# One vision-transformer block on one core: attention features of two images in three blocks of 128, new orders on all engines

## The chip, the cores and the metric

The kernel runs on one core of one Trainium2 chip. The metric is device time in microseconds (us). The kernel before took 706.57 us, the median of 3 runs (703.64 to 708.98).

## The reference

The input is 64 images of 224x224x3, read as 14x14 patches of 16x16, so there are 196 tokens of 768 pixels per image. Three layers follow, each added to a running `h` of 196 tokens by 192 features:

```python
h = tok(x) = patches @ W + b                       # 768 -> 192
# attention, on layernorm(h): 12 heads of 16 features
z = softmax(W_A^T x_ln, over tokens)               # one weight per head and token
out[i] = sum_j z[(j - i) % 196] / 196 * V[j]       # circular correlation over tokens, V = x_ln @ W_V
h = h + out @ W_proj + b_proj
# soft mixture of 8 experts with 4 slots each, on layernorm(h), rows scaled to length 1
logits = Xn @ slots;  D = softmax over tokens;  C = softmax over the 32 slots
h = h + C @ up(gelu(down(D^T Xn)))
```

## The kernel before

**Attention by transform.** The circular correlation is done in the frequency domain. For each image the 196 normalized tokens are folded into sums and differences of two halves of 98 (`halves_sums`, on GpSimd, called POOL in the profile). `forward` multiplies them with a cosine and sine table; the result, `spec`, has features on partitions and 2 x 98 = 196 frequencies along a row. Features are in two blocks of 96 (`CH`), so a tensor of one image is 96 partitions by 2 x 196 = 392. `heads`, `turn_heads`, `head_tokens`, `turn_soft`, `head_coefs` make the softmax weights of the heads and their spectrum (`coef`). `values` multiplies the spectrum with W_V. `products` (VectorE, called DVE) and `spectra_sums` (POOL) multiply it with `coef`. `inverse` goes back to tokens, features on partitions again; `project` multiplies with W_proj. The bias of the projection rides along as a 97th row of W_proj against a row of ones. `residual` adds `h` and takes the statistics of the next layernorm.

**Two-part products.** `values`, `inverse` and `project` use a reduced 4-byte type (fp32r) in two parts: a value is split into `hi` (rounded, made on ScalarE, called ACT) and `lo` (the rest, made by a subtraction). `mm_parts` makes each product from three matmuls: hi*hi, hi*lo, lo*hi. So `values` has 2 token halves x 2 feature blocks x 3 = 12 matmuls per image, `inverse` 2 x 2 x 3 = 12, `project` 12. The other matmuls are plain fp32, and one of them is two instructions in the trace.

**Steps.** Four images are a quad; 16 quads. The order of each engine's work is written out by hand in a function `step(s)` per engine, run for s = -1 to 17. Step s holds the attention of quad s, the transforms of quad s+1, the mixture of experts of quad s-1, and up to seven tiles of the patch embedding (`turn` on DVE, `embed` on TensorE, called PE, `rows` on DVE). There are 98 tiles of 128 tokens. 17 come before the steps; steps -1 to 3 and 7 to 10 have seven each, step 4 six, steps 5, 6 and 11 four, later ones none. Steps 12 to 15 run three dummy tiles on PE instead (`keep_warm`). Engines meet through semaphores: each function begins with its `wait_ge` and ends with a `then_inc`. PE, DVE, ACT and POOL each work strictly in the order of their `step`.

**What the steps of the prediction touch.** On PE: `forward`, `values`, `inverse`, `project` per image, `mm_parts`, `combine`, `turn_soft`, `head_coefs`, `logits`, `turn_logits`, `turn_combine` (L975 to L1159) and `step` (L1161). On ACT: `spectra` (two copies per image, L510, L511), `mixed` (L547), `soft_turned`, `logits_copy`, `unit`. On DVE: `products`, `u_low` (L749), `mixed_low` (L755), `combine_norm` (L811 to L815), `unit_moments`, `unit_scale`, `split_weights` (L840, L843). On POOL: `spectra_low` (L442), `spectra_sums` (L449), `rstd` (L425), `roots` (L454). Weights arrive at the start by DMAs on ACT's queue: `pack` (all small tables), W_V and W_proj; `split_weights` waits for them. The eight PSUM banks: one for the embedding, two (`A`) for the transforms and heads, one each for values (`V`), inverse (`I`), projection (`J`), two (`F`) for the experts.

Of the kernel before, what the change touches and what calls it, by code (L numbers as in the profile page):

```python
# [19 lines left out]
HALF = TOK // 2  # L20
QTR = HALF // 2
DIM = 192
CH = DIM // 2
PIX = PATCH * COLORS
# [24 lines left out]
def tables():  # L49
# [29 lines left out]
    for n in range(NE):  # L79
# [9 lines left out]
          ("mask", 128, 2 * SLOTS), ("one", 128, 1), ("w_a", CH, 64), ("slots", CH, 2 * SLOTS), ("scale", CH, 1),  # L89
# [12 lines left out]
def laid_out(W):  # L102
# [4 lines left out]
    w_a = np.zeros((CH, 2, 32), np.float32)  # L107
    w_a[:, :, 0:HEADS] = split(W["L0_attn_W_A"])
# [4 lines left out]
    for n in range(NE):  # L113
# [6 lines left out]
             "one": t["one"], "w_a": w_a, "slots": split(W["L0_ffn_slot_params"].reshape(DIM, SLOTS)),  # L120
# [6 lines left out]
    w_p = np.zeros((CH + 1, 2, DIM), np.float32)  # L127
    w_p[0:CH] = split(W["L0_attn_W_proj"])
    w_p[CH, 1] = W["L0_attn_b_proj"]
    w_tok = W["L0_tok_W"].reshape(4, KQ, BLK, DIM).transpose(0, 2, 1, 3).reshape(128, KQ, DIM)  # L130
    return {"pack": pack, "w_v": split(W["L0_attn_W_V"]), "w_p": w_p, "w_tok": w_tok}
# [39 lines left out]
def build(nc, x, tok_b, pack, w_v_in, w_p_in, w_tok_in, out):  # L171
    ctx = ExitStack()
    with ctx:
# [24 lines left out]
        w_a = const("w_a", "p (s h) -> p s h", s=2)  # L198
# [7 lines left out]
        w_v_parts = sb_parts("w_v", [CH, 2, DIM])  # L206
        w_p_parts = sb_parts("w_p", [CH + 1, 2, DIM])
# [17 lines left out]
        sumdif = [sb(f"sumdif{i}", [HALF, 2, DIM]) for i in range(QI)]  # L225
        spec = [sb(f"spec{i}", [CH, 2, TOK]) for i in range(QI)]
        spec_parts = [sb_parts(f"spec{i}", [CH, 2, TOK]) for i in range(QI)]
# [10 lines left out]
        u_parts = [sb_parts(f"u_spec{i}", [HALF, 2, DIM]) for i in range(2)]  # L238
        mix_parts = [sb_parts(f"mix_t{i}", [CH + 1, 2, TOK]) for i in range(2)]
# [19 lines left out]
        w_v = xn[0:CH, 0, :, :]  # L259
        w_p = xn[0:CH + 1, 1, :, :]  # L260

        bank = [ctx.enter_context(nc.psum_tensor(f"bank{i}", [128, 512], F32)) for i in range(8)]
        HB, A, V, I, J, F = bank[0], bank[1:3], bank[3], bank[4], bank[5], bank[6:8]
        Y = (V, I, F[0], F[1])
# [4 lines left out]
        s_zero = sem("s_zero")  # L269
# [13 lines left out]
        s_sd = sem("s_sd")  # L283
        s_A = sem("s_A")
# [58 lines left out]
        N_FIRST, N_CONST = 32, 48  # L343
# [14 lines left out]
        def move_h(engine, quad, g, halves_c=(0, 1)):  # L358

            src = first_rows if g == 0 else h_rows[g % 2]  # L360
            done = s_h[quad % 3] if g == LAST[quad] else s_he[g % 2]
            for i, c, at, r0, count in PIECES[quad][g]:
                if c in halves_c:
                    engine.dma_start(h[quad % 3][at * GRID:(at + count) * GRID, c, i, :],
                                     src[r0:r0 + count, :, :]).then_inc(done, 16)

# [55 lines left out]
        def _(pool):  # L422
# [5 lines left out]
            def halves_sums(k, i):  # L428
                b = k * QI + i
                pool.wait_ge(s_xln, b + 1)  # L430
                after(pool, s_A, b - 3)
                a = xln[i]
                nc.gpsimd.tensor_tensor(sumdif[i][:, 0, :], a[:, 0, :], a[:, 1, :], ALU.add)  # L433
                nc.gpsimd.tensor_tensor(sumdif[i][:, 1, :], a[:, 0, :], a[:, 1, :],  # L434
                                        ALU.subtract).then_inc(s_sd, 1)

            def spectra_low(k, i):
                b = k * QI + i
                pool.wait_ge(s_spec, b + 1)
                after(pool, s_B, b - 3)  # L440
                hi, lo = spec_parts[i]
                nc.gpsimd.tensor_tensor(lo[:, :, :], spec[i][:, :, :], hi[:, :, :].bitcast(F32),  # L442
                                        ALU.subtract).then_inc(s_spec_lo, 1)
# [8 lines left out]
            def roots(k):  # L452
                pool.wait_ge(s_var2, k + 1)
                nc.gpsimd.tensor_tensor(sm2[:, 5:7, :, :], sm2[:, 2:4, :, :], halves[0:HALF, :, :, :],  # L454
                                        ALU.pow).then_inc(s_root, 1)

            def step(s):
# [6 lines left out]
                on(spectra_low, s, 2)  # L464
                on(spectra_sums, s, 1)
                on(spectra_low, s, 3)
                on(rstd, s + 1)
                on(spectra_sums, s, 2)
                on(halves_sums, s + 1, 0)
                on(halves_sums, s + 1, 1)  # L470
                on(spectra_sums, s, 3)
                on(halves_sums, s + 1, 2)
                on(halves_sums, s + 1, 3)
                on(spectra_low, s + 1, 0)
                on(spectra_low, s + 1, 1)
                on(roots, s)
# [4 lines left out]
            nc.gpsimd.memset(mix_parts[0][0][CH:CH + 1, :, :].bitcast(F32), 1.0)  # L481
            nc.gpsimd.memset(mix_parts[1][0][CH:CH + 1, :, :].bitcast(F32), 1.0).then_inc(s_zero, 1)
            pool.wait_ge(s_zero, 1)
# [3 lines left out]
            for s in range(-1, QUADS):  # L487
# [3 lines left out]
        def _(act):  # L491
# [12 lines left out]
            def spectra(k, i):  # L504
                b = k * QI + i
                act.wait_ge(s_A, b + 1)
                after(act, s_B, b - 3)
                after(act, s_spec_lo, b - 3)
                src = two_halves(A[i % 2], CH, TOK)
                nc.scalar.copy(spec[i][:, :, :], src)  # L510
                nc.scalar.copy(spec_parts[i][0][:, :, :], src).then_inc(s_spec, 1)  # L511

            def heads_evac(k):
                act.wait_ge(s_zp, 5 * k + 1)
                nc.scalar.copy(zh[:, :], A[0][:, 0:TOK]).then_inc(s_zh, 1)

            def heads_turned(k):
                act.wait_ge(s_zp, 5 * k + 2)
                nc.scalar.copy(zh_t[:, :, :], two_halves(A[1], HALF, 128)).then_inc(s_zht, 1)

            def heads_exp(k):
                act.wait_ge(s_zmax, k + 1)
                nc.scalar.activation(z_e[:, :], A[0][:, 0:TOK], ACT.Exp, bias=z_m[:, 0:1],
                                     accum_out=z_m[:, 1:2]).then_inc(s_zexp, 1)

            def soft_turned(k):
                act.wait_ge(s_zp, 5 * k + 4)
                nc.scalar.copy(z_t[:, :, :], two_halves(A[1], HALF, 128)).then_inc(s_zt, 1)

            def coefs(k):  # L530
                act.wait_ge(s_zp, 5 * k + 5)
                after(act, s_v, QI * k)
                c = A[0][0:HALF, 0:3 * QI * HEADS].rearrange("p (k b h) -> p k b h", k=3, b=QI)
# [3 lines left out]
            def u_high(k, i):  # L537
                b = k * QI + i
                act.wait_ge(s_u, b + 1)
                after(act, s_E, b - 1)  # L540
                nc.scalar.copy(u_parts[i % 2][0][:, :, :], u_spec[i % 2][:, :, :]).then_inc(s_u_hi, 1)

            def mixed(k, i):
                b = k * QI + i
                act.wait_ge(s_E, b + 1)
                after(act, s_D, b - 1)
                nc.scalar.copy(mix_parts[i % 2][0][0:CH, :, :], two_halves(I, CH, TOK)).then_inc(s_mix, 1)  # L547

            def unit(k, i):
                b = k * QI + i  # L550
                if i == 0:
                    act.wait_ge(s_unit, k + 1)
                    after(act, s_XS, k)
# [47 lines left out]
            def step(s):  # L601
# [4 lines left out]

                on(soft_turned, s)
                on(unit, s - 1, 0)
                on(coefs, s)
                on(unit, s - 1, 1)  # L610
                on(unit, s - 1, 2)
                on(unit_evac, s - 1, 0)
                on(unit, s - 1, 3)
                on(unit_evac, s - 1, 1)
                on(u_high, s, 0)
                on(unit_evac, s - 1, 2)
                on(unit_evac, s - 1, 3)
                on(logits_copy, s - 1)
                on(u_high, s, 1)
                on(mixed, s, 0)  # L620
                on(dispatch_exp, s - 1)
                on(dispatch_evac, s - 1)
                on(normed, s + 1, 0)
                on(normed, s + 1, 1)
                on(u_high, s, 2)
                on(combine_exp, s - 1)
                on(mixed, s, 1)
                on(normed, s + 1, 2)
                on(normed, s + 1, 3)
# [12 lines left out]
                on(heads_turned, s + 1)
                on(heads_exp, s + 1)
# [7 lines left out]
            act.dma_start(w_v, w_v_in).then_inc(s_const, 16)  # L651
            act.dma_start(w_p, w_p_in).then_inc(s_const, 16)
# [4 lines left out]
            for s in range(-1, QUADS + 1):  # L657
# [3 lines left out]
        def _(dve):  # L661
# [71 lines left out]
            def products(k, i):  # L733
# [526 lines left out]
```

## Time and profile before

| what | us |
|---|---|
| median of the runs (3 runs, 703.64 to 708.98) | 706.57 |
| the profiled execution's own time | 703.2 |
| span of the profiled execution, first to last instruction | 701.4 |
| busy in it: PE matmuls | 640.4 (91%) |
| busy in it: PE weight loads | 594.0 (85%) |
| busy in it: DVE | 507.1 (72%) |
| busy in it: ACT | 368.5 (53%) |
| busy in it: POOL | 291.6 (42%) |

The busy time of an engine is the time in which at least one of its instructions ran, so a matmul that lasts 250 ns and starts 90 ns after the one before adds 90 ns. Weight loads (PEld) are instructions of their own, one per matmul. A step's length is read from the start of one `turn_soft` (L1013 on PE) to the next.

### The profile page before, as it was taken

To read this page: it belongs to the slowest core of one execution; us is meant where nothing else is said; L and a number is where in the kernel's file an instruction comes from. 1 tells how busy PE (TensorE), PEld (TensorE's weight loads), DVE (VectorE), ACT (ScalarE), POOL (GpSimd) and SP (SyncE) were. 2 spreads that over 40 slices of the span, in tenths; PEclk is the share of its full clock that TensorE was granted. 3 is DMA by queue.
4 is the path that set the end of the run, shared out by engine and by line. 5 is a ranking of instruction groups with operands and counts; after the bars stand their busy time and mean duration, and the time that the engine had idled before them with its cause. 6 is when DMAs were issued, how large, how long until landed. Compare 5 with 4: busy or idle time off the path is not lost.

```text
span 701.4 us, 16978 instructions
## 1 busy us (share of the span) xinstructions
PE 640.4 (91%) x6440; PEld 594.0 (85%) x6440; DVE 507.1 (72%) x1393; ACT 368.5 (53%) x880; POOL 291.6 (42%) x297
## 2 busy tenths in 40 slices
PE   3947999999999999999999999999998898989874
PEld 3946899999999998989999999999997888888752
DVE  2645397869788877978887969788876858585732
ACT  0000443656556565757565656556566757575442
POOL 0010372735454462737361734454463727272210
PEclk9979999999999999999999999999999999999975
DMA  9967727261827254027155361820202020000011
GB/s 242 277 156 160 159 61 155 62 120 41 174 66 159 66 126 97 13 66 163 37 107 120 84 125 38 180 68 2 61 11 68 4 62 10 22 17 16 20 35 35
DMA packets 64044, 61.12 MB, mean 87 GB/s; under 512 B 5531, under 2 KB 63708, under 8 KB 63836
## 3 DMA queue, kind: packets, MB, share of 16 engines
q1 hardware_dynamic: 57874, 54.47, 34.9%
q10 hardware_dynamic: 6090, 5.57, 3.0%
q8 instruction: 52, 0.85, 0.5%
q14 instruction: 28, 0.23, 0.1%
HBM read 40.75 MB, written 9.63 MB: 72 GB/s over the span
## 4 chain that ended last, share of the span: by engine, by line
PE 64%; issue 13%; POOL 7%; DVE 5%; DMA 4%; ACT 4%; ACTq 2%; DVEq 0%; POOLq 0%
PE bank L951 59%; DMA xn<-in_w_p 4%; POOL spec_lo L442 2%; ACTq L355 2%; POOL sm L454 2%; PE bank L1080 2%; POOL sm L425 1%; DVE c_n L815 1%; POOL u_spec L449 1%; DVE u_spec_lo L749 1%; ACT xln L500 1%; DVE sm L720 1%; PE bank L1120 1%; ACT xn L556 1%; PE bank L1126 0%
## 5 line engine op out<-in xcount | busy, mean ns | idle before, releaser
L951 PE MATMUL bank<-w_tok,x_t 128*128 128x192 f32 x1320 | 240.3, 334 | 25.7 <-DVE x_t L673 23.9
L951 PEld LDWEIGHTS bank<-w_tok,x_t 128*128 128x128 f32 x1320 | 218.3, 194 | 34.4 <-issue 17.6
L449 POOL TENSOR_TENSOR u_spec<-v_own,v_cross 98x384 f32<-98x384 f32 x64 | 64.3, 1005 | 115.6 <-DVE v_cross L742 115.6
L454 POOL TENSOR_TENSOR sm<-sm,halves 98x16 f32<-98x16 f32 x16 | 46.6, 2911 | 135.2 <-DVE sm L781 135.2
L673 DVE STREAM_TRANSPOSE x_t<-x_raw 128x768 f32<-128x768 f32 x98 | 93.0, 961 | 10.8 <-DMA x_raw<-in_x 10.8
L442 POOL TENSOR_TENSOR spec_lo<-spec,spec_hi 96x392 fp32r<-96x392 f32 x64 | 74.3, 1161 | 18.5 <-ACT spec_hi L511 18.5
L951 PE MATMUL bank<-w_p_hi,mix_t_hi 96*98 96x192 f32 (+1 forms) x256 | 66.8, 261 | 6.1 <-DVE mix_t_lo L755 6.1
L686 DVE TENSOR_TENSOR h_rows<-bank,b_tok 128x192 f32<-128x192 f32 x98 | 34.2, 349 | 49.6 <-PE bank L951 49.6
L951 PE MATMUL bank<-w_v_hi,spec_hi 96*98 96x192 f32 x256 | 69.2, 270 | 0.0
L951 PE MATMUL bank<-inv_hi,u_spec_hi 98*96 98x196 f32 x256 | 68.4, 267 | 0.1
L556 ACT ACTIVATE xn<-h_rows,sm 98x192 f32<-98x192 f32 x128 | 61.1, 541 | 8.8 <-DVE sm L791 8.8
L951 PE MATMUL bank<-w_p_hi,mix_t_lo 96*98 96x192 f32 x256 | 65.0, 254 | 0.0
L951 PE MATMUL bank<-inv_hi,u_spec_lo 98*96 98x196 f32 x256 | 64.8, 253 | 0.0
L951 PE MATMUL bank<-inv_lo,u_spec_hi 98*96 98x196 f32 x256 | 64.8, 253 | 0.0
L951 PE MATMUL bank<-w_v_hi,spec_lo 96*98 96x192 f32 x256 | 64.6, 253 | 0.0
L951 PE MATMUL bank<-w_v_lo,spec_hi 96*98 96x192 f32 x256 | 64.5, 252 | 0.0
L951 PE MATMUL bank<-w_p_lo,mix_t_hi 96*98 96x192 f32 (+1 forms) x256 | 64.4, 252 | 0.0
L500 ACT ACTIVATE xln<-h,sm 98x192 f32<-98x192 f32 x128 | 59.5, 537 | 5.1 <-DVE sm L720 5.1
L765 DVE TENSOR_TENSOR h_rows<-bank,h 98x384 f32<-98x384 f32 x64 | 34.9, 545 | 30.3 <-PE bank L951 30.2
L951 PE MATMUL bank<-pack,sumdif 98*96 98x98 f32 x512 | 55.7, 251 | 0.7 <-POOL sumdif L434 0.6
L433 POOL TENSOR_TENSOR sumdif<-xln 98x192 f32<-98x192 f32 x64 | 40.6, 634 | 29.5 <-ACT xln L500 29.5
L951 PEld LDWEIGHTS bank<-pack,sumdif 98*96 98x96 f32 x512 | 49.4, 163 | 3.4 <-POOL sumdif L434 2.1
(121 smaller groups left out, 1440.4 us busy)
## 6 DMA issues: line engine op xcount, KB each, us to landing
x_raw<-in_x SPq DMA_DIRECT2D x192, 168.0 KB, 5.4
out<-h_rows SPq DMA_DIRECT2D x32, 294.0 KB
h<-h_rows SPq DMA_DIRECT2D x114, 73.5 KB
x_raw<-in_x SPq DMA_DIRECT2D x16, 96.0 KB, 7.2
x_raw<-in_x ACTq DMA_DIRECT2D x16, 96.0 KB, 7.6
pack<-in_pack ACTq DMA_DIRECT2D x1, 1198.0 KB
x_raw<-in_x SPq DMA_DIRECT2D x16, 72.0 KB, 6.1
x_raw<-in_x ACTq DMA_DIRECT2D x16, 72.0 KB, 6.5
```

The source lines that it names most:

```text
L355: engine.dma_start(x_raw[s][BLK * a:BLK * a + BLK, u, :, a0 * PIX:a1 * PIX], part[a, :, :, a0 * PIX:a1 * PIX]).then_inc(s_x_first[chunk], 16)
L433: nc.gpsimd.tensor_tensor(sumdif[i][:, 0, :], a[:, 0, :], a[:, 1, :], ALU.add)
L442: nc.gpsimd.tensor_tensor(lo[:, :, :], spec[i][:, :, :], hi[:, :, :].bitcast(F32), ALU.subtract).then_inc(s_spec_lo, 1)
L449: nc.gpsimd.tensor_tensor(u_spec[i % 2][:, :, :], v_own[i % 2][:, :, :], v_cross[i % 2][:, :, :], ALU.add).then_inc(s_u, 1)
L454: nc.gpsimd.tensor_tensor(sm2[:, 5:7, :, :], sm2[:, 2:4, :, :], halves[0:HALF, :, :, :], ALU.pow).then_inc(s_root, 1)
L500: last = nc.scalar.activation(xln[i][:, c, :], h[k % 3][:, c, i, :], ACT.Identity, bias=sm[:, 4, c, i:i + 1], scale=sm[:, 1, c, i:i + 1])
L556: last = nc.scalar.activation(xn[:, i, c, :], h1[:, c, q * QI + i, :], ACT.Identity, bias=sm2[:, 4, c, i:i + 1], scale=sm2[:, 1, c, i:i + 1])
L673: nc.vector.transpose(x_t[n % XT][:, :, :, :].rearrange("p c u t -> p u c t"), x_raw[s][:, :, :, w * PIX:(w + 1) * PIX]).then_inc(s_turn, 1)
L686: nc.vector.tensor_tensor(dst[:, j, :], src[:, 0:DIM], b_tok[:, :], ALU.add).then_inc(s_rows, 1)
L765: nc.vector.tensor_tensor(h1[:, :, q * QI + i, :], J[0:HALF, 0:2 * DIM].rearrange("p (c d) -> p c d", c=2), h[k % 3][:, :, i, :], ALU.add) ...
L951: return nc.tensor.matmul(dst, lhsT, rhs, start=start, stop=stop, **kw)
L1080: last = nc.tensor.transpose(F[i % 2][0:CH, at:at + HALF], xn[:, i, c, s * CH:(s + 1) * CH], ident[0:HALF, 0:HALF])
```

## The change

Two images (a pair) now share tensors: 2 x 192 = 384 features make three blocks of 128 partitions. Block 0 is image 0's first 128 features, block 1 holds 64 features of each, block 2 is image 1's last 128.

- `forward` per pair: 2 x 3 matmuls with 128 weight columns (before 2 images x 4 with 96). `inverse` per pair: 3 x 2 x 3 = 18 matmuls with 128 weight columns (before 2 x 12 with 96).
- `values` and `project` per pair (`two_images`): still 24 matmuls. Twelve use all 128 rows of an image's own block. Twelve use the shared block: 64 rows each, image 0 in partitions 0 to 63, image 1 in 64 to 127, in turns and into different banks.
- `spectra`, `mixed`, `mixed_low`, `spectra_low` go by pairs on 128 x 588 elements (before per image on 96 x 392).
- The bias leaves the matmul: POOL adds it to `h` in place, per image (`biased`, 98 x 384); `residual` waits for that.
- `unit_moments`, `roots`, `unit_scale` go by pairs of images instead of once per quad.
- The weights come in six DMAs of 128 x 192, doubled over the blocks, and are split one by one; `pack` has 256 more columns.
- PSUM: one region of two banks (`X3`) serves `forward` and `inverse`; `W[0]`, `W[1]` serve `values` and `project` of image 0 and 1 of a pair; `Z` serves the heads.
- The orders in `step` are new on PE, ACT, DVE and POOL.

```diff
+            def two_images(parts, w_parts):
+                for c in range(2):
+                    tk = slice(c * HALF, (c + 1) * HALF)
+                    dst = [W[i][0:HALF, c * DIM:(c + 1) * DIM] for i in range(2)]
+                    for i in range(2):
+                        mm_parts(dst[i], [part[:, 2 * i, tk] for part in parts], [part[:, 2 * i, :] for part in w_parts],
+                                 stop=False)
+                    for a, b in ((0, 0), (0, 1), (1, 0)):
+                        for i in range(2):
+                            rows = slice(64 * i, 64 * i + 64)
+                            last = mm(dst[i], parts[a][rows, 1, tk], w_parts[b][rows, 1, :], start=False, stop=(a == 1))
+                return last
...
-                for s in range(2):
+                for j in range(3):
                     for c in range(2):
-                        last = mm_parts(I[0:CH, s * TOK:(s + 1) * TOK],
-                                        [part[:, c, s * CH:(s + 1) * CH] for part in u_parts[i % 2]],
+                        last = mm_parts(X3[:, j, :], [part[:, c, 128 * j:128 * j + 128] for part in u_parts],
...
+            def biased(k, i):
                 b = k * QI + i
+                pool.wait_ge(s_xln, b + 1)
+                nc.gpsimd.tensor_tensor(h[k % 3][:, :, i, :], h[k % 3][:, :, i, :],
+                                        b_p.unsqueeze(1).to_broadcast([HALF, 2, DIM]), ALU.add).then_inc(s_hb, 1)
```

The new order of PE in one step (waits as in the functions above):

```python
combine(s-2); turn_heads(s); tile(0); head_tokens(s); turn_units(s-1,0); turn_units(s-1,1); values(s,0)
tile(1); turn_soft(s); turn_units(s-1,2); head_coefs(s); turn_units(s-1,3); tile(2); logits(s-1)
turn_logits(s-1); values(s,1); turn_dispatch(s-1); inverse(s,0); slot_inputs(s-1); tile(3)
turn_combine(s-1); project(s,0); turn_slots(s-1); inverse(s,1); expert_down(s-1); tile(4)
forward(s+1,0); project(s,1); tile(5); forward(s+1,1); tile(6); expert_up(s-1); heads(s+1)
```

The new order of DVE, from the products on: `products 0, 1; rows(2); norm_shift; slot_max; combine_sub; u_low 0, 1; products 2, 3; combine_norm; turn(4); mixed_low(s,0); slot_recip; u_low 2; rows(3); slot_inputs; u_low 3; turn(5); turn(6); residual 0; mixed_low(s,1); residual 1; rows(4); unit_moments(s,0); hidden_blocks; residual 2; rows(5); residual 3; unit_scale(s,0); unit_moments(s,1); rows(6)`. Of POOL: `spectra_sums 0, 1; biased 1; spectra_sums 2, 3; biased 2; halves_sums 0; biased 3; halves_sums 1, 2, 3; roots 0; biased(s+1,0); spectra_low 0; roots 1; spectra_low 1; rstd`.

## Rows read from the trace of the kernel before

**Rows 1.** Windows by step: us; busy (x instructions) of PE, PEld, DVE, ACT, POOL; PEclk, DMA share, GB/s.

```profile
0.00:50.40 50.40, 29.75 (x168) 29.49 (x168) 22.11 (x43) 0.00 (x0) 3.02 (x9) 0.93 0.92 225
157.60:196.70 39.10, 39.10 (x407) 36.88 (x405) 32.08 (x88) 23.06 (x55) 18.19 (x18) 1.00 0.48 104
273.40:308.10 34.70, 33.55 (x370) 31.02 (x368) 29.30 (x82) 22.85 (x55) 17.79 (x18) 1.00 0.15 37
571.40:606.80 35.40, 32.01 (x357) 29.15 (x356) 24.75 (x74) 22.88 (x55) 18.11 (x18) 1.00 0.10 25
672.00:701.40 29.40, 15.09 (x137) 9.17 (x136) 7.82 (x22) 10.81 (x24) 1.24 (x1) 0.61 0.15 42
```

**Rows 2.** Waits of PE, longest, stretch 571.4 to 606.8: us in total, times, longest.

```profile
PE bank L1126 <- DVE c_n L815: 1.2, 1, 1.2
```

**Rows 3.** Timeline of PE, step of quad 7: start us, duration us, instructions.

```profile
339.27 0.91 PE L951 MATMUL bank<-y,c_t 32*98 32x192 f32 x16
...
342.83 0.38 PE L1013 MATMUL bank<-pack,z_n 128*98 128x128 f32 x2
342.97 0.33 PE L951 MATMUL bank<-w_v_hi,spec_hi 96*98 96x192 f32 x1
343.14 0.25 PE L951 MATMUL bank<-w_v_lo,spec_hi 96*98 96x192 f32 x1
...
344.13 1.16 PE L951 MATMUL bank<-z_t,pack 98*98 98x48 f32 x12
345.13 2.18 PE L951 MATMUL bank<-w_tok,x_t 128*128 128x192 f32 x12
...
352.54 0.25 PE L951 MATMUL bank<-w_v_hi,spec_lo 96*98 96x192 f32 x1
352.72 0.89 PE L951 MATMUL bank<-xn_t,slots_n 96*32 96x196 f32 x16
353.54 0.33 PE L951 MATMUL bank<-inv_hi,u_spec_hi 98*96 98x196 f32 x1
...
354.71 0.38 PE L1097 MATMUL bank<-pack,lg 128*98 128x128 f32 x2
...
363.30 0.85 PE L951 MATMUL bank<-pack,sumdif 98*96 98x98 f32 x8
363.98 0.33 PE L1126 MATMUL bank<-pack,c_n 98*128 98x98 f32 x2
```

**Rows 4.** Groups by form, weight loads of 32 and 128 columns: busy us, mean ns.

```profile
L951 PEld LDWEIGHTS bank<-pack,zh_t 98*128 98x128 f32 x64 | 10.1, 189 | 4.9 <-issue 3.5 <-ACT zh_t L519 1.4
L951 PEld LDWEIGHTS bank<-xn_t,slots_n 96*32 96x32 f32 x256 | 7.8, 112 | 3.1 <-ACT xn_t L562 0.9
```

**Rows 5.** Timeline of ACT, same step: the copies behind `turn_soft` and `logits`.

```profile
343.25 0.37 ACT L528 COPY z_t<-bank 98x256 f32<-98x256 f32 x1 [1.26 <-PE bank L1013]
353.70 0.32 ACT L566 COPY lg<-bank 128x196 f32<-128x196 f32 x1 [1.46 <-PE bank L951]
```

**Rows 6.** Groups by form, POOL and DVE.

```profile
L442 POOL TENSOR_TENSOR spec_lo<-spec,spec_hi 96x392 fp32r<-96x392 f32 x64 | 74.3, 1161 | 18.5 <-ACT spec_hi L511 18.5
L449 POOL TENSOR_TENSOR u_spec<-v_own,v_cross 98x384 f32<-98x384 f32 x64 | 64.3, 1005 | 115.6 <-DVE v_cross L742 115.6
L454 POOL TENSOR_TENSOR sm<-sm,halves 98x16 f32<-98x16 f32 x16 | 46.6, 2911 | 135.2 <-DVE sm L781 135.2
L673 DVE STREAM_TRANSPOSE x_t<-x_raw 128x768 f32<-128x768 f32 x98 | 93.0, 961 | 10.8 <-DMA x_raw<-in_x 10.8
L742 DVE TENSOR_TENSOR v_cross<-bank,coef 98x384 f32<-98x384 f32 x64 | 34.8, 544 | 0.0
```

**Rows 7.** One DVE instruction by tile: duration ns min/median/max over 16 executions.

```profile
L815 DVE TENSOR_TENSOR c_n<-c_s,c_m x16: 424/1096/1100, 137.1 to 686.5; 98x256 f32<-98x256 f32 x16
```

**Rows 8.** Timeline of DVE at the start: the wait for the weights and two pieces of `split_weights`.

```profile
45.66 0.22 DVE L846 TENSOR_TENSOR slots_sq<-pack 96x64 f32<-96x64 f32 x1 [3.99 <-DMA xn<-in_w_p]
...
48.44 0.16 DVE L853 TENSOR_SCALAR slot_norm<-slot_norm 96x8 f32<-96x8 f32 x1
```

More of the change, by code:

```diff
@@ new lines, in values, with inverse @@
+            def values(k, p):
+                pair = 2 * k + p
+                if pair == 0:
+                    pe.wait_ge(s_parts, 14)
+                    pe.wait_ge(s_rows, GRID)
+                pe.wait_ge(s_spec_lo, pair + 1)
+                if p == 0:
+                    after(pe, s_h1, QI * k)
+                else:
+                    pe.wait_ge(s_v, QI * k + 2)
+                last = two_images(spec_parts[p], w_v_parts)
+                last.then_inc(s_B, 1)
+            def inverse(k, p):
+                pair = 2 * k + p
+                pe.wait_ge(s_u_lo, k * QI + 2 * p + 2)
+                if p == 0:
+                    after(pe, s_o, QI * (k - 1))
+                else:
+                    pe.wait_ge(s_mix_lo, pair)
+                for j in range(3):
@@ L1069, in project @@
+            def project(k, p):
+                pair = 2 * k + p
+                pe.wait_ge(s_mix_lo, pair + 1)
+                if p == 0:
+                    pe.wait_ge(s_v, QI * k + QI)
+                else:
+                    pe.wait_ge(s_h1, QI * k + 2)
+                last = two_images(mix_parts[p], w_p_parts)
                 last.then_inc(s_D, 1)
@@ L1188, in step @@
-                on(turn_logits, s - 1)
-                tile(2)
-                on(turn_dispatch, s - 1)
-                on(values, s, 3)
-                on(project, s, 0)
-                on(inverse, s, 1)
+                on(turn_dispatch, s - 1)
+                on(inverse, s, 0)
                 on(slot_inputs, s - 1)
                 tile(3)
+                on(turn_combine, s - 1)
+                on(project, s, 0)
+                on(turn_slots, s - 1)
+                on(inverse, s, 1)
@@ L1196, in step @@
+                on(expert_down, s - 1)
+                tile(4)
                 on(forward, s + 1, 0)
-                on(turn_combine, s - 1)
+                on(project, s, 1)
+                tile(5)
                 on(forward, s + 1, 1)
-                on(turn_slots, s - 1)
-                on(inverse, s, 2)
-                on(project, s, 1)
-                on(expert_down, s - 1)
-                on(forward, s + 1, 2)
-                on(inverse, s, 3)
-                on(project, s, 2)
```

445 lines of the change are left out of this document (209 added, 236 removed).

## Prediction

> **What bounds the kernel now.** First the busy times by step. In a step with seven embedding tiles, PE is busy for all of its 39.10 us, while DVE has 32, ACT 23 and POOL 18 [rows 1]. PE's clock is granted in full there (1.00, the 2.4 GHz level). These steps are as long as PE's work: a microsecond of DVE, ACT or POOL saved in them is worth nothing, one of PE is worth one. Steps with four tiles (34.7 us, PE 33.55) and with dummy tiles (35.4, PE 32.01) have gaps [rows 1]; the waits of PE name them, the longest 1.2 us behind DVE's `combine_norm` [rows 2]. There the order of waits counts, and PE's work only with it. The last stretch, 29.4 us with PE busy for 15 at clock 0.61, is one chain of dependent work [rows 1].
>
> Busy time can't tell what a matmul costs, since matmuls overlap; the timeline can. The fp32r matmuls of `values` start 0.09 us apart: (344.13 - 343.14)/11 [rows 3]. A whole image takes 1.16 us, with 0.07 lost on the first. `inverse` takes 354.71 - 353.54 = 1.17. So I count starts, not durations.
>
> **PE, part by part, per quad.**
>
> *inverse*: 48 matmuls become 36. At the old pitch that would save a quarter of 4 x 1.17 = 4.7 us. But the weights grow from 96 to 128 columns. What a wide load costs is seen where little streams behind it: twelve matmuls of `head_coefs` move only 48 columns, with 98 weight columns, and take 345.13 - 344.13 = 1.00 us, 83 ns each [rows 3]. Load durations grow from 112 ns at 32 columns to 189 at 128, 0.80 ns a column [rows 4]. I scale: 83 x 128/98 = 108 ns, above the present pitch of about 91. Then 36 x 0.108 + 2 x 0.07 = 4.0, a gain of 0.7. Ends: 4.1 (the slope added to today's pitch, 91 + 32 x 0.8 = 117 ns, would make 4.35; gain 0.3) and 91 ns (3.4; gain 1.3). I take 0.7, since the 48-column row is the nearest case of a load that sets the pace.
>
> *forward*: an image takes 363.98 - 363.30 = 0.68 us for 8 instructions [rows 3], so 2.7 a quad. After: 24 instructions at 0.108 = 2.6. Gain 0.1, at most 0.7 at the old pitch of 85 ns.
>
> *values and project*: the count stays at 24 for a pair; gain comes only if half-height matmuls of two images overlap. `combine` is the nearest row: 16 matmuls of 32 rows take 0.91 us [rows 3], where one after another at 192 columns x 2 passes / 2.4 GHz = 0.16 they would take 2.6. So row groups overlap in fp32; I assume it for fp32r. But going into and out of a divided array costs: before `logits` the gap between starts is 0.18 instead of 0.09, and the burst itself takes 353.54 - 352.72 = 0.82, where four groups side by side need 4 x 0.163 = 0.65 [rows 3]. That is 0.09 + 0.17 = 0.26 a burst, and a call has two bursts. A call: 12 x 0.09 + 6 x 0.09 + 2 x 0.26 + 0.07 = 2.21, against 2 x 1.16 = 2.32. Four calls a quad: gain 0.4. Ends: boundaries free, gain 2.5; no overlap, 24 x 0.09 + 0.59 = 2.75 a call, loss 1.7.
>
> PE's work so falls by 0.7 + 0.1 + 0.4 = 1.2 us a quad.
>
> **New waits of PE.** Two are certain from the new order. `turn_logits` now comes straight behind `logits`. Today `logits_copy` starts at 353.70 and takes 0.32, while PE was through with `logits` at 353.54 [rows 3, 5]: 0.5 us idle that `inverse` covers now. And `head_coefs` follows `turn_soft` with only one `turn_units` (0.28) between: the transposes start at 342.83, the copy ends at 343.62 [rows 3, 5], PE is through at 342.83 + 0.14 + 0.28 = 343.25: 0.4 idle that `values` covers now. Sum 0.9 a full step. The tightest of the others is `project(s,0)` behind `mixed_low(s,0)`. From the end of `values(s,1)`, DVE has four products (0.54 each), `combine_norm` (1.1 and two short ones, 0.6), `turn(4)` (0.96) [rows 6, 7] and `mixed_low` (0.8): 5.6 by durations, about 5.1 as DVE's instructions overlap by some 0.1 each. PE has `turn_dispatch` 0.15, `inverse` 2.0, `slot_inputs` 0.8, an embedding tile 2.0 and `turn_combine` 0.2 meanwhile: 5.15. It fits with under 0.1 us to spare. Behind a late `mixed_low` on DVE stand `u_low 2, 3`, `slot_inputs` and all residuals, for which `turn_slots`, `inverse(s,1)` and `project(s,1)` wait. The rest I laid out start by start in the same way; in a full step it fits. `residual`'s new wait for the bias adds costs nothing: POOL has done them by the middle of the step, the residuals stand in its second half. So a full step changes by -1.2 + 0.9 = -0.3.
>
> **The other engines.** ACT: eight `spectra` copies of 392 become four of 588, `mixed` likewise: less work, no gain, since PE covers it. POOL: two `spectra_low` of 588 (1.5 x 1.16) for four save 1.2; four `biased` at the price of `u_spec` (same size) add 4 x 1.0; `roots` in two halves adds a second start, some 0.4 [rows 6]: 18 + 3.2 = 21 us of 39, hidden by PE; without that cover the bias adds stand before `halves_sums`, and `forward` waits for those. DVE: `unit_moments` and `unit_scale` twice add about 13 short instructions, some 1.5 us with their waits, `mixed_low` gives 0.5 back: 33 of 39, cover still there, but thin. SP's queue keeps its order; the stores wait for `output 3`, which comes about 5 us later in the step and still some 14 us ahead of the `residual` that needs the buffer: nothing.
>
> **Start.** DVE waits for the weights until 45.66 and splits them until 48.44 [rows 8]; PE has run dry by then. 425 KB more (590 KB for 296 KB of weights, 131 KB of tables) at 225 GB/s [rows 1] is +1.9 us, eight more instructions in the split some +1. Against that, `forward` of quad 0 now has two tiles more in front of it while POOL makes its sums; I take 2.9 back. Ends -3 and +3.
>
> **Sum.** Eight steps bound by PE (1 to 4, 7 to 10): -0.3 each, -2.4. Step 0 (no `logits` yet): -0.8. Steps 5 and 6: four tiles, and the tile that covered `combine_norm` and `mixed_low` ahead of `project(s,0)` is missing (its PE idle comes to 1.4, that before `turn_combine` 0.7, before `turn_soft` 0.7): +0.6 each, +1.2. Steps 11 to 15: laid out the same way, 34.3 to 34.9 for 35.4, -0.7 each, -3.5. Tail: pairs let the first two images' statistics, the 2.9 us power and their normalization run under the last `project`: -3. Start 0. Total -8.5 from the profiled execution's 703.2, which is 3.4 under the median of 706.57. From the median: **698 us**, -1.2%.
>
> **Rivals.**
>
> *Faster: wide loads don't set the pace.* Then `inverse` gains another 0.6 and `forward` 0.6, 16 x 1.2 = 19 us: 679. For it: no row has an fp32r load of 128 columns. Against it: the slope of [rows 4]. The Trainium skill, "TensorE: Matmul & The Clock Gate", section "Weight-path perf modes", gives a fast load to weights of exactly 128 columns whose type is not FP32; no run here shows whether fp32r counts as such. If the burst boundaries were free too, 2.1 more a quad: about 650.
>
> *Slower: DVE comes late.* Place: `mixed_low(s,0)`, under 0.1 us ahead of its need. `combine_norm`'s last instruction takes 1.10 us in most executions and 0.42 where POOL has nothing to do [rows 7], so POOL's reads hold up DVE's. POOL has 3 us more of them, in the middle of DVE's `u_low`. One such hold at `u_low` and one at `mixed_low`'s predecessors add 1.3 us a step to PE's wait; with the same 0.3 net gain that is +1.0 to +1.5 a step, 16 x 1.3 = +21: 720. It decides as soon as DVE loses more than the 0.1 us. The Trainium skill, "SBUF — State Buffer", section "Who interferes with whom", says that a DVE instruction with two SBUF inputs contends with a GpSimd instruction that reads SBUF; [rows 7] agrees.
>
> *Slower: halves don't overlap.* 2.1 us a quad lost against my sum: 698 + 34 = 732. The row of `combine` speaks against it.
>
> *No change:* the two certain waits and a third of their size eat the 1.2 us, and the tail gives 1 instead of 3: about 705.
>
> **Chances.** Less than 1% can't be told from no change here (7 us). My forecast, 690 to 709: 0.50, of which two thirds are under 699.5. Faster by loads: 0.15; faster still: 0.04. DVE late: 0.16. No overlap: 0.08. No change: 0.07. So faster 0.51, same 0.25, slower 0.24. The range takes in the load rival and the DVE rival, 677 to 722; the own range of the forecast is 690 to 709.
>
> **What the profile after would show.** `inverse` starts 108 ns apart (91: the load rival). The six pairs of a call start within 0.09 of each other, with gaps of about 0.2 at both ends (0.09 between single halves: no overlap). PE waits of 0.5 at `turn_logits` and 0.4 at `head_coefs` in each step. No wait over 0.2 of `project(s,0)` in full steps; one of 1 us or more, by `mixed_low`, is the DVE rival. Full steps of 38.8, steps 12 to 15 of 34.7. What would make me wrong most: a wait I laid out as covered that isn't, since sixteen steps repeat it.

## The result, and the profile after

The changed kernel takes 720.58 us (median of 4 runs, 713.57 to 724.35) where the kernel before takes 705.11 beside it: 1.017 times as long, interval 1.012 to 1.022. The ratio is of means, without the run of 724.35, which is over 1.5% above the fastest, and without the profiled execution of the kernel before. The changed kernel is slower; the forecast was 698, faster. The profiled execution is the fastest of the four, 713.57 us with a span of 711.8. The four times stand in the order of their mean granted clock: 713.57 at 0.963, 719.61 at 0.956, 721.55 at 0.949, 724.35 at 0.947. (The kernel before: 703.2 at 0.974.)

The page after, busy times and the chain of work that ended last:

```profile
PE 648.4 (91%) x6120; PEld 573.7 (81%) x6120; DVE 515.8 (72%) x1561; ACT 344.8 (48%) x784; POOL 323.6 (45%) x343
...
PE 84%; DVE 7%; ACT 4%; issue 2%; DMA 1%; ACTq 1%; POOL 0%; DVEq 0%
```

PE is busy for 8 us more than before, with 12 matmuls a quad fewer in `inverse` and 8 instructions fewer in `forward`. Where, the windows by step show (a step now read from one `combine` to the next; columns as in [rows 1]): start, step 3, step 5, step 6, step 11, and the end.

```profile
0.00:50.40 50.40, 32.43 (x175) 32.20 (x176) 23.91 (x51) 0.00 (x0) 2.05 (x7) 0.94 0.95 231
193.15:232.87 39.72, 39.12 (x388) 35.15 (x385) 32.80 (x99) 21.53 (x49) 19.93 (x22) 1.00 0.47 101
270.60:306.80 36.20, 33.50 (x352) 29.22 (x348) 29.68 (x93) 21.42 (x49) 20.28 (x22) 1.00 0.15 35
306.80:344.40 37.60, 34.92 (x352) 30.45 (x348) 29.75 (x93) 21.42 (x49) 20.21 (x22) 0.95 0.50 106
503.30:543.10 39.80, 37.98 (x352) 33.25 (x348) 28.83 (x93) 21.53 (x49) 19.71 (x22) 0.87 0.13 30
684.40:711.80 27.40, 12.84 (x124) 7.24 (x124) 7.79 (x22) 10.88 (x24) 1.08 (x1) 0.59 0.16 45
```

Two things are to be seen. A full step takes 39.72 us where it took 39.08: PE, which had no gap, now has 0.6 of them and no less work. And the steps with four tiles or fewer, which I call light, differ among themselves by their clock: steps 5 and 6 issue the same 352 matmuls, but step 6 has PE busy for 1.4 us more, at a granted clock of 0.95; step 11 is at 0.87 and takes 39.8, where the kernel before needed 36.96 at 1.00.

Set against the kernel before, from `combine` to `combine`, in us: up to the first `combine` -0.6; steps 2 to 4 +1.5; steps 5 and 6 +1.5, +2.9; steps 7 to 10 +2.6; steps 11 to 15 +2.8, +0.8, -0.6, +0.9, +0.7; behind the last step -2.0. The sum is +10.4, the difference of the two spans. The light steps carry 9.0 of it. In the other runs, of which there is no profile, they probably carry more: the median is 7 us above this execution, with a lower clock.

**A full step.** The timeline of PE in the step of quad 7 (the columns of [rows 3]):

```profile
349.31 0.25 PE L972 MATMUL bank<-w_v_hi,spec_lo 128*98 128x192 f32 x1
349.49 0.33 PE L972 MATMUL bank<-w_v_hi,spec_hi 64*98 64x192 f32 x2
349.66 0.25 PE L972 MATMUL bank<-w_v_lo,spec_hi 64*98 64x192 f32 x2
349.75 0.25 PE L972 MATMUL bank<-w_v_hi,spec_lo 64*98 64x192 f32 x2
349.93 0.33 PE L972 MATMUL bank<-w_v_hi,spec_hi 128*98 128x192 f32 x1
350.10 0.25 PE L972 MATMUL bank<-w_v_lo,spec_hi 128*98 128x192 f32 x1
...
351.07 2.22 PE L972 MATMUL bank<-w_tok,x_t 128*128 128x192 f32 x12
353.13 0.38 PE L1033 MATMUL bank<-pack,z_n 128*98 128x128 f32 x2
353.35 0.50 PE L1106 MATMUL bank<-pack,xn 98*96 98x98 f32 x4
353.97 1.24 PE L972 MATMUL bank<-z_t,pack 98*98 98x48 f32 x12
...
358.82 0.42 PE L1123 MATMUL bank<-pack,lg 128*98 128x128 f32 x2 [0.47 <-ACT lg L587]
...
361.50 0.34 PE L972 MATMUL bank_x<-inv_hi,u_spec_hi 98*128 98x196 f32 x1
...
363.66 0.88 PE L972 MATMUL bank<-xn,d_t 98*32 98x192 f32 x16
```

The two halves of a pair do run side by side: each "x2" row is a pair, and the next starts 0.09 later. But every change between 128 rows and 64 costs 0.09 on each side: 349.31 to 349.49 is 0.18, 349.49 to 349.66 0.17, and out again 0.18 and 0.17. A burst of three pairs takes 0.61 (349.40 to 350.01, the pitch of 0.09 taken off both neighbours), twelve half matmuls 1.22; as twelve full ones they would take 12 x 0.09 = 1.08. A call so takes 2.27 us (348.80 to 351.07), and the tile behind it 2.06 instead of 1.97. The two certain waits are there: 0.47 at `turn_logits`, and 0.34 at `head_coefs` (353.97 - 353.35 - 0.28). `inverse` takes 363.66 - 361.50 = 2.16 for 18 matmuls, 0.111 apart. The list of PE's waits for this step holds nothing but the 0.5 of `lg`: `project(s,0)` doesn't wait.

**A light step.** Step 11 of the changed kernel around its longest wait: the timeline of PE, and then busy times by windows of 2 us.

```profile
530.15 0.48 PE L972 MATMUL bank<-xs_t,pack 96*32 96x16 f32 x32
531.85 2.34 PE L972 MATMUL bank_x<-pack,sumdif 98*128 98x98 f32 x12 [1.22 <-DVE mix_t_lo L772]
533.89 0.46 PE L972 MATMUL bank<-w_p_hi,mix_t_hi 128*98 128x192 f32 x1
534.15 0.37 PE L972 MATMUL bank<-w_p_lo,mix_t_hi 128*98 128x192 f32 x1
```

```profile
528.00:530.00 2.00, 2.00 (x20) 2.00 (x18) 1.16 (x3) 1.52 (x4) 2.00 (x5) 1.00 0.31 58
530.00:532.00 2.00, 0.78 (x35) 0.61 (x35) 1.06 (x2) 1.73 (x2) 0.84 (x2) 1.00 0.07 20
532.00:534.00 2.00, 2.00 (x13) 2.00 (x14) 1.83 (x13) 0.65 (x3) 0.00 (x0) 0.60 0.00 0
534.00:536.00 2.00, 2.00 (x14) 1.66 (x14) 0.62 (x3) 1.20 (x2) 1.94 (x2) 0.50 0.00 0
...
542.00:544.00 2.00, 2.00 (x34) 1.21 (x34) 0.32 (x2) 1.02 (x4) 2.00 (x2) 0.84 0.34 78
```

Up to 530 PE is full at 1.00. Then come 0.4 us of 16-column matmuls and 1.22 of waiting for `mixed_low`. The clock falls to 0.50, the 1.2 GHz level, and stays there until 542, though PE is busy for every moment of that stretch: `project` takes 3.96 us in it (533.89 to 537.85) instead of 2.28. The wait itself is 1.2 us; what follows costs some four to five (half of 10.2 us is 5.1; run 1 below takes 3.9 us less in this step). The kernel before waits as long in its light steps ([rows 2] and another 1.1 for `mix_t_lo`) at 1.00. Between its first 54 and its last 34 us it shows no such stretch; the changed kernel shows four there, at 327, 532, 556 and 641 us, the first, second and fourth of them directly behind the wait for `mixed_low`, the third behind two shorter waits, 0.57 and 0.47. The wait alone doesn't decide: it is 1.2 us in each of the steps 5, 6 and 11 to 14, and in 5, 12 and 13 the clock stays at 1.00 behind it.

The Trainium skill, "TensorE: Matmul & The Clock Gate", section "HAM oscillation — how this bites in real kernels", has the clock fall where PE idles for longer than in this wait. The trace differs: the granted clock fell right behind a wait of 1.22 us.

**Smaller rows.** One tile on DVE (answer to [rows 7]), then groups of POOL by form (to [rows 6]), then DVE's first piece behind the split weights (to [rows 8]).

```profile
L835 DVE TENSOR_TENSOR c_n<-c_s,c_m x16: 424/808/816, 133.2 to 695.7; 98x256 f32<-98x256 f32 x16
```

```profile
L456 POOL TENSOR_TENSOR h<-h,pack 98x384 f32<-98x384 f32 x64 | 62.0, 969 | 0.0
L477 POOL TENSOR_TENSOR sm<-sm,halves 98x8 f32<-98x8 f32 x32 | 52.8, 1651 | 101.0 <-DVE sm L800 101.0
L464 POOL TENSOR_TENSOR spec_lo<-spec,spec_hi 128x588 fp32r<-128x588 f32 x32 | 46.2, 1444 | 1.8 <-ACT spec_hi L533 1.8
```

```profile
46.09 0.16 DVE L874 TENSOR_SCALAR slot_norm<-slot_norm 96x8 f32<-96x8 f32 x1
```

POOL's new prices are those of the forecast (a bias add 0.97, two halves of the power 2 x 1.65 for 2.91), or below it (`spectra_low` 1.44 for 1.74). `combine_norm`'s last instruction got shorter, 0.81 for 1.10. The weights are split 2.4 us earlier, not later.

### The profile page after: what moved, and what is told of

Same layout as the page of the kernel before. It is cut to its first block, busy times and chain, and to the rows that moved or that the text cites. A ratio compares the mean times of both kernels' runs of the same rounds, so it can differ in the third digit from the quotient of the medians.

```text
span 711.8 us, 16379 instructions
## 1 busy us (share of the span) xinstructions
PE 648.4 (91%) x6120; PEld 573.7 (81%) x6120; DVE 515.8 (72%) x1561; ACT 344.8 (48%) x784; POOL 323.6 (45%) x343
## 4 chain that ended last, share of the span: by engine, by line
PE 84%; DVE 7%; ACT 4%; issue 2%; DMA 1%; ACTq 1%; POOL 0%; DVEq 0%
PE bank L972 64%; PE bank_x L972 14%; PE bank L1106 2%; DVE v_cross L759 1%; DVE mix_t_lo L772 1%; DVE v_own L759 1%; DMA x_raw<-in_x 1%; PE bank L1146 1%; PE bank L1020 1%; PE bank L1123 1%; ACT z_t L550 1%; DVE c_n L835 1%; ACT lg L587 1%; PE bank L1130 1%; ACT xn L577 1%
## 5 line engine op out<-in xcount | busy, mean ns | idle before, releaser
L477 POOL TENSOR_TENSOR sm<-sm,halves 98x8 f32<-98x8 f32 x32 | 52.8, 1651 | 101.0 <-DVE sm L800 101.0
L972 PE MATMUL bank<-w_p_hi,mix_t_hi 128*98 128x192 f32 (+1 forms) x256 | 60.5, 321 | 5.2 <-DVE mix_t_lo L772 3.5
L456 POOL TENSOR_TENSOR h<-h,pack 98x384 f32<-98x384 f32 x64 | 62.0, 969 | 0.0
L972 PE MATMUL bank<-w_v_hi,spec_hi 128*98 128x192 f32 (+1 forms) x256 | 59.0, 312 | 0.5 <-DVE v_cross L759 0.5
L972 PE MATMUL bank_x<-inv_hi,u_spec_hi 98*128 98x196 f32 x192 | 54.8, 286 | 0.4 <-DVE u_spec_lo L766 0.3
L972 PE MATMUL bank_x<-pack,sumdif 98*128 98x98 f32 x384 | 50.7, 284 | 4.9 <-DVE mix_t_lo L772 4.9
L972 PE MATMUL bank_x<-inv_hi,u_spec_lo 98*128 98x196 f32 x192 | 52.8, 275 | 0.0
L972 PE MATMUL bank_x<-inv_lo,u_spec_hi 98*128 98x196 f32 x192 | 52.5, 274 | 0.0
L972 PE MATMUL bank<-w_p_hi,mix_t_lo 128*98 128x192 f32 (+1 forms) x256 | 50.5, 261 | 0.0
L972 PE MATMUL bank<-w_p_lo,mix_t_hi 128*98 128x192 f32 (+1 forms) x256 | 50.5, 261 | 0.0
```

Of the source, the lines that this page charges most:

```text
L456: nc.gpsimd.tensor_tensor(h[k % 3][:, :, i, :], h[k % 3][:, :, i, :], b_p.unsqueeze(1).to_broadcast([HALF, 2, DIM]), ALU.add).then_inc(s_h ...
L477: nc.gpsimd.tensor_tensor(sm2[:, 5:7, :, at], sm2[:, 2:4, :, at], halves[0:HALF, :, :, at], ALU.pow).then_inc(s_root, 1)
L972: return nc.tensor.matmul(dst, lhsT, rhs, start=start, stop=stop, **kw)
```

## The experiments

Two questions were open: why do the light steps lose, and why does a full step not gain? The texts on record give the theories letters: **A**, the waits in the light steps let PE's clock fall; **C**, the half-height matmuls are what lowers it; **D**, POOL's bias adds hold up DVE and so make the waits; **A2**, the form of A after the first four runs, in which half-height matmuls make the stretches longer. The first four kernels ran on one chip (the kernel before: 706.93), the other four on another (706.82). All but the seventh are edits of the changed kernel.

**1. The waits filled.** PE runs four fp32 matmuls (1.3 us) into the unused bank of the embedding where the light steps lack a tile.

```diff
+            FILL = {5: (3,), 6: (3,), 11: (4,), 12: (4,), 13: (4,), 14: (4,), 15: (4,)}
+            def fill(s, t):
...
+                for k in range(4):
+                    mm(HB[:, 0:DIM], w_tok[:, k, 0:128], w_tok[:, k, :])
```

> Edit: PE gets four dummy fp32 matmuls (8 instructions, 1.3 us) at the place of the missing tile just ahead of the two long waits for mixed_low: tile 3 in steps 5 and 6, tile 4 in steps 11 to 15. Theory A (the clock): PE idle for 1.2 us there is what lowers the granted clock to 0.50 for some 4 to 10 us afterwards; with work in its place the clock stays at 1.00 in steps 4 to 14, and the time falls from 720 to about 706, ratio to the kernel before 1.00, with less spread. Theory B (PE's waits and work themselves cost it): a wait is replaced by work of the same length, so the time stays at 718 to 722, ratio 1.017. Theory C (the half-height matmuls lower the clock): low stretches stay, 718 to 722.

Measured: 706.73 (705.56 to 741.18), ratio to the kernel before 1.001 (0.997 to 1.004). Steps 5, 6 and 11, windows:

```profile
270.60:306.80 36.20, 34.77 (x363) 30.55 (x359) 29.69 (x93) 21.42 (x49) 20.09 (x22) 1.00 0.15 35
306.78:342.95 36.17, 34.75 (x361) 30.54 (x357) 29.70 (x93) 21.43 (x49) 20.10 (x22) 1.00 0.52 110
501.77:537.62 35.85, 34.65 (x361) 30.62 (x357) 28.06 (x89) 21.44 (x49) 18.43 (x21) 1.00 0.13 31
```

More work on PE, and 14 us less time. Step 6 falls from 37.6 to 36.17 and step 11 from 39.8 to 35.85, both at 1.00; the wait for `mixed_low` is 0.2 in steps 5 and 6 and gone in step 11. Step 5, which is at 1.00 with and without the fill, takes 36.2 us in both: the fill by itself gains nothing, which leaves nothing for theory B. Between the two profiled executions the light steps give nearly all of the difference (7.1 of 7.2 us). The other kernels agree: in steps 5, 6 and 11 the five forms of the changed kernel without the fill (itself and runs 2, 3, 4 and 6) show a low stretch in 11 of 15 steps, the three with it (runs 1, 5 and 8) in none of 9. That the clock costs the changed kernel most of what it lost in its light steps, and that a little dummy work buys it back, is shown. Not all of A's forecast came true: two low stretches of 3.4 us are left (551 and 657 us), and the spread didn't shrink, as three of the ten runs took 712, 732 and 741 us, at mean clocks of 0.963, 0.932 and 0.916.

**2. The two certain waits covered.** Tiles 1 and 2 are each cut in two; the second halves go behind `turn_soft` and behind `logits`.

```diff
-                tile(1)
+                tile(1, range(3))
...
+                tile(1, range(3, KQ))
```

> Edit: embed of tile 1 is cut in halves around turn_soft and turn_units(s-1,2), that of tile 2 around logits, so that head_coefs and turn_logits have half a tile (1 us) of cover. Theory B: full steps go from 39.72 to 38.9, nine or ten steps by 0.8, so -8 us: 712, ratio 1.005. Theory A: the same -8 in the full steps, but the low clock in the later steps stays, so the ratio stays above 1.00 and the mean granted clock near 0.95 to 0.96. If the waits are only moved to the next place in the order (inverse or project behind DVE): under -3 us.

Measured: 721.09, ratio 1.022 (1.014 to 1.031). Full steps take 39.67. The waits of 0.34 and 0.47 are gone, and another one has come, in the timeline of PE:

```profile
368.81 0.43 PE L1132 MATMUL bank<-pack,d_e 128*98 128x128 f32 x2
369.57 0.36 PE L972 MATMUL bank_x<-inv_hi,u_spec_hi 98*128 98x196 f32 x1 [0.33 <-DVE u_spec_lo L766]
```

PE comes to `inverse(s,0)` earlier, and DVE's `u_low` isn't ready. A full step is bound twice, and the two waits are worth almost nothing alone; both theories had put them at 8 us.

**3. No bias adds on POOL.** `biased` and the wait of `residual` for it are left out, so the output lacks the projection's bias.

```diff
-                on(biased, s, 1)
...
-                dve.wait_ge(s_hb, b + 1)
```

> Leaves out the bias of the projection: POOL's four bias adds and the wait of residual for them are gone (the output lacks b_proj). Theory D (POOL's reads hold up DVE, and DVE is late at mixed_low): the waits for mixed_low of 1.2 us shrink by half or more, the time falls by 8 us or more. Theories A and B: those waits come from the place of mixed_low behind the inverse and ACT's copy and stay within 0.3 us; full steps stay at 39.7; time within 4 us of the changed kernel.

Measured: 734.05, ratio 1.038 (1.030 to 1.045). Step 5 in windows, and the longest wait of PE in it (total, times, longest):

```profile
270.60:311.30 40.70, 38.00 (x351) 33.48 (x348) 29.36 (x93) 21.42 (x49) 16.33 (x18) 0.87 0.13 30
```

```profile
PE bank L967 <- DVE mix_t_lo L768: 1.2, 1, 1.2
```

POOL does 4 us less in a step, the wait for `mixed_low` stays at 1.2, and the time gets worse by clock alone: step 5, at 1.00 and 36.2 us in the changed kernel, is at 0.87 here. Theory D has fallen; the 4 us that A and B allowed are exceeded too. The run also shows how loosely the clock hangs on the program: the same wait is followed by a low stretch in step 5 in this kernel and not in the other.

**4. All 128 rows in the shared block.** The half-height matmuls become full ones; the output then mixes the two images of a pair in the features of the shared block.

```diff
-                            rows = slice(64 * i, 64 * i + 64)
-                            last = mm(dst[i], parts[a][rows, 1, tk], w_parts[b][rows, 1, :], start=False, stop=(a == 1))
+                            last = mm(dst[i], parts[a][:, 1, tk], w_parts[b][:, 1, :], start=False, stop=(a == 1))
```

> The twelve half-height matmuls of a call use all 128 rows of the shared block instead of the 64 of one image (the output then mixes the two images' shared features). No divided array, no overlap of two. A call takes 24 x 0.09 + 0.07 = 2.23 us instead of 2.28, so a full step is 0.2 us shorter (39.5): dividing the array bought nothing. If the overlap is worth 6 x 0.09 and entering costs less than I think: a call 2.5 or more, full step 40.6 or more. Theory C (half-height matmuls count less for the clock): no low stretches in steps 4 to 14, about 706. Theory A: low stretches as before, 715 to 722.

Measured: 702.24, ratio 0.993 (0.991 to 0.996). A full and a light step in windows, and the timeline of a call and the tile behind it:

```profile
192.34:231.50 39.16, 38.56 (x389) 36.26 (x385) 32.83 (x99) 21.44 (x49) 19.95 (x22) 1.00 0.47 103
306.11:343.61 37.50, 34.71 (x353) 31.97 (x349) 29.80 (x93) 21.43 (x49) 20.26 (x22) 0.95 0.49 107
```

```profile
347.94 0.31 PE L972 MATMUL bank<-w_v_hi,spec_hi 128*98 128x192 f32 x1
...
348.54 0.34 PE L972 MATMUL bank<-w_v_hi,spec_hi 128*98 128x192 f32 x2
348.72 0.34 PE L972 MATMUL bank<-w_v_lo,spec_hi 128*98 128x192 f32 x2
...
350.16 2.13 PE L972 MATMUL bank<-w_tok,x_t 128*128 128x192 f32 x12
352.13 0.38 PE L1033 MATMUL bank<-pack,z_n 128*98 128x128 f32 x2
```

Here the "x2" rows are two matmuls one behind the other, 0.18 for both. The call takes 2.22 us instead of 2.27, the tile 1.97 instead of 2.06: 0.14 a call, 0.56 a step with its four calls, which is the whole difference of the full steps (39.72 to 39.16). In bursts of three pairs, half-height matmuls that overlap are slower than full-height ones in series. Low stretches remain (step 6 is at 0.95), so theory C fails as it was set down, and A's 715 to 722 was missed as well; but from step 2 up to the tail each lasts 3.4 us, and all ten runs of this kernel are within 3 us.

**5. Both remedies with the whole computation.** The weights of the shared block are given twice, with zeros in the other image's 64 rows (eight blocks instead of six), so that all 128 rows can be used; and the fill of 1.

```diff
+        own = [blocks[1].copy(), blocks[1].copy()]
+        own[0][64:], own[1][0:64] = 0.0, 0.0
+        w_vp += [blocks[0], own[0], blocks[2], own[1]]
...
+                            last = mm(dst[i], parts[a][:, 1, tk], w_parts[b][:, 1 + 2 * i, :], start=False, stop=(a == 1))
```

> Edits: the shared block's matmuls use all 128 rows, with weights whose other half is zero (the values are those of the reference), and the eight dummy instructions of the first experiment stand ahead of the waits in steps 5, 6 and 11 to 15. Theory A (a PE wait of 1.2 us behind mixed_low lowers the clock): full steps 39.16 as with full rows, none of the low stretches of steps 5 and 6, time 697 to 700, ratio 0.985 to 0.993, below both kernels. If the fill costs what it saves once the low stretches are only 3.4 us long: 702 to 703.

Measured: 696.61 (696.33 to 699.37), ratio 0.987 (0.983 to 0.990): faster than both kernels. Steps 3, 6 and 11 in windows:

```profile
191.76:230.93 39.17, 38.57 (x389) 36.26 (x385) 32.81 (x99) 21.42 (x49) 19.95 (x22) 1.00 0.47 102
304.10:340.03 35.93, 34.41 (x361) 31.72 (x357) 29.48 (x93) 21.43 (x49) 19.96 (x22) 1.00 0.52 111
496.70:532.00 35.30, 34.09 (x361) 31.72 (x357) 28.04 (x89) 21.33 (x49) 18.43 (x21) 1.00 0.13 32
```

No low stretch is left between 80 and 670 us. The four combinations: neither 720.6, fill 706.7, full rows 702.2, both 696.6. The gains (14 and 18, together 24) overlap, which fits that both act on the clock; full rows also shorten each full step, by 0.55.

**6. Full rows in `project` alone.** As 4 for `project`; `values` stays as in the changed kernel.

```diff
-                last = two_images(mix_parts[p], w_p_parts)
+                last = two_images(mix_parts[p], w_p_parts, 128)
```

> Only project uses all 128 rows of the shared block (its output then mixes two images); values stays in half-height matmuls. Theory A2 (what PE does in the low stretch decides how long it lasts: project(s,1) stands right behind the long wait, and half-height matmuls hold the clock down): all low stretches are 3.4 us, mean clock 0.965 or more, full steps 39.45, time about 705. Rival (length is chance, or set by the wait): stretches of 10.2 us and more stay, time 712 to 720.

Measured: 703.34, ratio 0.996 (0.994 to 0.999). Steps 3 and 11:

```profile
192.14:231.56 39.42, 38.83 (x388) 35.68 (x384) 32.83 (x99) 21.42 (x49) 19.97 (x22) 1.00 0.47 102
500.11:537.23 37.12, 34.69 (x352) 31.45 (x348) 27.97 (x89) 21.32 (x49) 18.41 (x21) 0.95 0.12 30
```

Two of four calls give half of the step's gain, 0.3. The clock falls in steps 6, 11, 12 and 15 (325, 530, 564 and 670 us), in the first three as in the changed kernel, but for 3.4 us each: step 11, whose low stretch lasts from 532 to 542 in the changed kernel, has one of 3.4 here. `project` runs in three of the four stretches of the changed kernel, the one of 10 us among them (`values` in the one at 556), so A2 fits: its half-height matmuls go with the long ones. It isn't the only thing that makes them long, as the next run shows.

**7. The kernel before without its dummy tiles** (`keep_warm` of steps 12 to 15).

```diff
-                    elif 12 <= s < QUADS and t in (0, 5, 6):
-                        keep_warm()
```

> The kernel before without its three dummy tiles in steps 12 to 15: PE has 6 us less work a step there and waits more. Theory A: low stretches appear in steps 12 to 15, mean clock 0.965 or less, time 700 to 715 though PE does less. Without an effect of waits on the clock: steps of 33 instead of 35.5, 695 to 699, clock 0.974.

Measured: 739.61 (731.63 to 743.4), ratio 1.038 (1.032 to 1.045), more than expected. Step 12 in windows, and PE's timeline where the clock falls:

```profile
533.53:577.73 44.20, 39.51 (x321) 34.82 (x320) 23.70 (x76) 22.93 (x55) 17.66 (x18) 0.65 0.12 28
```

```profile
534.37 0.93 PE L951 MATMUL bank<-pack,zh_t 98*128 98x196 f32 x4
536.85 0.43 PE L1013 MATMUL bank<-pack,z_n 128*98 128x128 f32 x2 [1.56 <-DVE z_n L731]
537.04 0.34 PE L951 MATMUL bank<-w_v_hi,spec_hi 96*98 96x192 f32 x1
```

With 36 instructions fewer a step, PE is busy for 7.5 us longer in it (39.51 to 32.01 in [rows 1]): the granted clock is 0.50 from 537 on, behind a wait of 1.56 us, for 31 us of each step. So half-height matmuls aren't needed for long stretches: this kernel has none. What starts them isn't settled by this run. Up to this place in step 12 both kernels run the same program, and the first dummy tile stands behind it; the kernel before has the same wait in front of the same matmuls, and its clock stays at 1.00:

```profile
535.85 0.43 PE L1013 MATMUL bank<-pack,z_n 128*98 128x128 f32 x2 [1.56 <-DVE z_n L731]
536.21 0.25 PE L951 MATMUL bank<-w_v_lo,spec_hi 96*98 96x192 f32 x1
```

From step 13 on a dummy tile covers that wait in the kernel before. Without the dummies the clock falls in all four steps and comes back late; that they alone keep it up in step 12 isn't shown.

**8. Kernel 5 with an order for DVE and PE.** The cut tiles of 2, and DVE's `u_low 0, 1` ahead of `combine_sub`, so that `inverse(s,0)` need not wait.

```diff
+                tile(1, range(3))
...
+                tile(1, range(3, KQ))
```

> As e5_full_fill, with the halved embedding tiles around turn_soft and logits, and u_low 0 and 1 ahead of combine_sub on DVE, which was where the second experiment's gain went (0.6 us wait of inverse(s,0) for u_low). If that is so: full steps 38.6 to 38.8, 4 to 6 us less than e5_full_fill, 693 to 695. If the wait only moves on to combine_norm or mixed_low: within 2 us of e5_full_fill.

Measured: 705.73, ratio 0.999 (0.996 to 1.001): 9 us slower than kernel 5, where it should have been faster. A full step takes 39.55 for 39.17. PE starts `values(s,1)` 0.47 us earlier in it (13.93 us behind `combine` for 14.40), but `inverse(s,0)` only 0.11 earlier and `project(s,0)` 0.35 later (22.25 for 21.90): PE's early start ends in waits for DVE, whose later instructions have moved back. From 500 us on the waits for `combine_norm` come to 3.0 us where kernel 5 has 0.8, and two low stretches are back (549 and 628 us). This one other order is worse; PE's cuts and DVE's new place for `u_low` were tried only together, so which of them costs more isn't shown.

## Why the prediction was wrong

The span was forecast 8.5 us shorter and came out 10.4 longer. Those 18.9 us, by the terms of the sum:

- **Steps 11 to 15** (-0.7 each, -3.5; measured +4.6): 8.1 us. This is the step that failed: idle time of PE was priced at its own length, at the full clock that [rows 1] showed beside waits of the same size [rows 2]. What the runs show in its place is a granted clock of 0.50 for 3.4 to 10 us behind such a wait. Filled with dummy work, the same steps come to -1.0 together (run 1), so 5.6 of the 8.1 is the clock; the other 2.5 isn't assigned, and run 1 still has two low stretches in these steps. With full rows too they come to -5.7 (run 5). The clock was named nowhere among my rivals.
- **Steps 5 and 6** (+0.6 each; measured +1.5 and +2.9): 3.2 us, of which 1.4 is the clock in step 6. The rest stays at full clock (36.17 in run 1).
- **Full steps** (-0.3; measured +0.64): 6.1 us over the seven from step 2 on. The two waits were right: 0.9 forecast, 0.81 measured; but covering them gains only 0.05 (run 2), as DVE comes next. `inverse` was forecast at 108 ns and has 111, so 2 x 2.16 for 4 x 1.17 gains 0.36, not 0.7; `forward` gains 0.14 for 0.1. "Values and project" has the wrong sign: 2.21 a call was forecast and 2.27 measured, and 0.09 more falls on what comes behind the call, so 0.4 gained became 0.2 lost. I had the price of entering and leaving a divided array from `logits`, and then counted it with too little: a burst costs 0.61 where I had 0.53, as the first full matmul behind it is late as well. Run 4 takes just this away and gets the 0.56 back. The sum -0.36 - 0.14 + 0.2 + 0.81 is +0.5 of the 0.64; 0.13 stays unassigned.
- **Tail** (-3; measured -2.0) and **start** (with steps 0 and 1 -1.1; measured -0.6): 1.5 us. The weights, forecast to be ready 2.9 us later, are ready 2.4 earlier.

The Trainium skill, "TensorEngine Tiling (Array Packing)", section "Tiling Modes", says that a change of tiling mode drains TensorE. The trace agrees in that each change costs time, 0.09 us on each side; whether a drain is the reason isn't shown.

Of the rivals, the wide loads that don't set the pace are refuted by the pitch of 0.111; halves that don't overlap by the pairs; "DVE comes late" named the right wait in the wrong steps (none in the full ones) and the wrong cause (run 3). Its 720 was met by another mechanism, by luck. No change (705) would have come near if the clock had held: 706.7 in run 1.

What stays open: why a wait of 1.2 to 1.6 us lowers the clock in one step and not in another, even behind the same program (run 7), and in the kernel before less than in the changed one; and why half-height `project` goes with long stretches. The runs show the association, not the mechanism.

## What to carry to other kernels

Where steps of a kernel are short of TensorE work, price a wait of a microsecond by the clock as well: look at the granted clock behind each such wait, and try a few dummy matmuls in it before reordering. Half-height matmuls of two problems saved nothing here, in short bursts between full ones; zero-padded full-height matmuls were faster. Where an engine at its limit has waits of some tenths, ask which other engine is next before moving work into them.

## What the hardware showed that I had not expected

- The granted clock fell to 0.50 behind PE waits of 1.2 to 1.6 us and stayed there for 3 to 31 us, but not behind each of them: behind the same program and the same wait of 1.56 us it fell in one kernel and not in another. In the stretch of 10 us (532 to 542) PE didn't idle at all. Adding 8 PE instructions to each of seven steps made the changed kernel 14 us faster.
- Changing between 128-row and 64-row matmuls costs 0.09 us on each side of each change, so three pairs take 0.61 us where six full matmuls take 0.54.
- Fp32r matmuls with 128 weight columns start 0.111 us apart (196 columns moved), those with 98 weight columns 0.09 (192 moved).
